# Attention and a top-1 expert layer on one core: seven batches instead of six through the sorted path, with the first sorted group moved into the last attention

**Profile.** One profiled execution on the slowest core, in us unless ns is written; L12 is line 12 of the kernel. 1 busy time (PEld: TensorE's weight loads), 2 busy tenths in 40 slices (PEclk: granted clock), 3 DMA queues, 4 the chain that ended last, 5 costly groups with the idle time before them and its releaser, 6 DMA issues.

```text
span 750.3 us, 15388 instructions
## 1 busy us (share of the span) xinstructions
PE 728.9 (97%) x5105; PEld 510.8 (68%) x5105; DVE 557.5 (74%) x1987; ACT 531.6 (71%) x1546; POOL 384.1 (51%) x687
## 2 busy tenths in 40 slices
PE   6999999999999999999999999999999999999993
PEld 5666676667666676667666676667666676666772
DVE  3877758886788758875888758875888868965884
ACT  4888858886688858886788858886788758855440
POOL 5676634555254624554354634553454624441876
PEclk9999999999999999999999999999999999999997
DMA  9997000000000000000000000000000153021511
GB/s 318 297 296 233 3 1 1 2 8 8 1 1 1 16 1 2 2 8 8 2 1 1 16 1 1 1 8 9 2 1 1 37 153 94 13 85 53 142 49 30
DMA packets 22654, 35.78 MB, mean 48 GB/s; under 512 B 2457, under 2 KB 13729, under 8 KB 22576
## 3 DMA queue, kind: packets, MB, share of 16 engines
q1 hardware_dynamic: 20528, 31.38, 14.5%
q0 software_dynamic: 1760, 3.17, 1.3%
q10 hardware_dynamic: 288, 0.26, 0.1%
HBM read 13.94 MB, written 21.31 MB: 47 GB/s over the span
## 4 chain that ended last, share of the span: by engine, by line
PE 92%; DVE 3%; POOL 1%; issue 1%; ACT 1%; DMA 1%; POOLq 0%; ACTq 0%; DVEq 0%
PE bank L568 21%; PE bank L575 20%; PE bank L583 19%; PE bank L545 10%; PE bank L546 8%; PE bank L547 8%; PE bank L599 1%; PE bank L837 1%; PE bank L809 1%; POOL out L520 1%; PE bank L774 1%; DMA wk_raw<-in_wkT 1%; DVE out_sb L1290 0%; PE bank L782 0%; DVE h_last L1297 0%
## 5 line engine op out<-in xcount | busy, mean ns | idle before, releaser
L454 POOL TENSOR_SCALAR probs<-probs,rsums 128x512 f32<-128x512 f32 (+3 forms) x512 | 267.2, 538 | 321.9 <-DVE rsums L1044 314.2
L1038 DVE CUSTOM_DVE_ANT_0 bank<-bank,mask 128x512 f32<-128x512 f32 (+3 forms) x512 | 246.7, 503 | 76.7 <-PE bank L568 76.4
L884 ACT ACTIVATE probs<-bank,negmax 128x512 f32<-128x512 f32 (+3 forms) x512 | 267.6, 532 | 28.9 <-DVE negmax L1038 28.7
L575 PE MATMUL bank<-ident,probs 128*128 128x128 f32 x1280 | 175.0, 275 | 1.7 <-POOL probs L454 1.0
L1052 DVE COPY pT<-bank 128x512 f32<-128x512 f32 (+1 forms) x192 | 123.5, 643 | 71.5 <-PE bank L575 71.5
L575 PEld LDWEIGHTS bank<-ident,probs 128*128 128x128 f32 x1280 | 145.5, 140 | 35.8 <-DVE pT L1052 14.5
L583 PE MATMUL bank<-pT,v_sb 128*64 128x512 f32 (+3 forms) x1024 | 152.0, 439 | 0.1
L583 PEld LDWEIGHTS bank<-pT,v_sb 128*64 128x64 f32 x1024 | 68.1, 136 | 77.5 <-issue 59.2
L890 ACT ACTIVATE pT<-bank 128x512 f32<-128x512 f32 (+2 forms) x192 | 94.2, 491 | 33.8 <-PE bank L575 30.2
L884 ACT ACTIVATION_READ_ACCUMULATOR probs<-bank,negmax 128x1 f32 x512 | 107.2, 209 | 0.0
L568 PE MATMUL bank<-k_hi,q_lo 64*128 64x512 f32 (+3 forms) x512 | 102.6, 397 | 2.2 <-DVE k_lo L1048 1.5
(11 more groups left out here) (171 smaller groups left out, 977.8 us busy)
## 6 DMA issues: line engine op xcount, KB each, us to landing
sorted_rows<-fill SPq DMA_DIRECT2D x1, 16770.0 KB, 62.8
w_tile<-in_experts SPq DMA_DIRECT2D x31, 192.5 KB, 2.5
xs<-sorted_rows SPq DMA_DIRECT2D x31, 64.5 KB, 1.9
xT<-in_xT SPq DMA_DIRECT2D x1, 1792.0 KB, 10.3
w_all<-in_experts SPq DMA_DIRECT2D x1, 1540.0 KB, 8.2
wv_raw<-in_wvT SPq DMA_DIRECT2D x1, 512.0 KB, 4.8
wo_raw<-in_wo SPq DMA_DIRECT2D x1, 512.0 KB, 11.7
out<-out_last SPq DMA_DIRECT2D x2, 256.0 KB
```

The lines of the kernel that those rows point to most:

```text
L454: pool.tensor_scalar(rows, rows, rsums[:, par, i, h:h + 1], 1.0, ALU.mult, ALU.mult).then_inc(normed, 1)
L575: last = pe.transpose(t_bank[t_no][:, n * P:(n + 1) * P], probs[:, par, h, at:at + P], ident[:, :])
L884: act.activation(probs[:, par, h, rows_of(i)], s_bank[slot][h][:, 0:w], ACT.Exp, scale=-1.0, bias=negmax[:, par, i, h:h + 1], accum_out=su ...
L1038: dve.tensor_tensor_reduce(out=s, in0=s, in1=mask[:, S - w:S], scale=-1.0, scalar=-MASKED, op0=ALU.add, op1=ALU.min, accum_out=negmax[:, p ...
```

**Old kernel.**

| what | us |
|---|---|
| median of three runs | 755.75 |
| the profiled execution's own time | 752.02 |
| its span in the profile | 750.3 |
| TensorE (PE) busy, of the span | 728.9 |
| VectorE (DVE) busy | 557.5 |
| ScalarE (ACT) busy | 531.6 |
| GpSimd (POOL) busy | 384.1 |

**Reference program.**

```python
x = L0_attn_x                                     # 8, 512, 128
q, k, v = (einsum('ntc,hdc->nhtd', x, w) for w in (w_q, w_k, w_v))   # 16 heads of 64
a = softmax(where(causal, -inf, einsum('nhtd,nhsd->nhts', q, k) * scale), axis=3)
y = einsum('nhts,nhsd->nthd', a, v).reshape(n, t, -1) @ w_o
x = layernorm(x + y)
idx = argmax(softmax(x @ Wg + bg), axis=-1)       # one of 8 experts for each row
h = gelu(einsum('th,ehi->tei', x, W1) + b1, approximate=False)
x = layernorm(x + take_along_axis(einsum('tei,eih->teh', h, W2) + b2, idx))
```

**Modification.** Only the last batch stays dense; seven are sorted, so the sorted tiles become 35, in 9 groups (the last of three). Batch 6's rows are ranked and sent within the last batch's attention, a step sooner than other batches' (`places_at`). The tile table is worked out twice: first, at the end of batch 6, for the first 16 tiles, which take only tiles that are already full; then, at the end of batch 7, for the other 19. The expert layer of groups 0 and 1 is woven into the end of the last attention on TensorE, ScalarE and VectorE, and the dense batch's work comes after group 4's start. The sum of the second residual is written over `xb`, `xsT` and `hT` keep two groups, and a Gelu of a small constant tile stands ahead of the first copy. At the start, GpSimd waits for `early_split` (VectorE's and ScalarE's split of the first inputs) before it copies `wv`, and TensorE does ten multiplications of the identity where it did eight. The core of the diff (sizes of buffers, the dropped index of the second dense batch and the arithmetic of the two table parts are left out):

```diff
-    DENSE = (B - 2, B - 1)
-    SORTED = (B - 2) * NT
+    DENSE = (B - 1,)
+    SORTED = (B - 1) * NT
     WORK = SORTED + E - 1
+    AHEAD = 4 * NT
     GROUPS = -(-WORK // NT)
...
+        def places_at(b):
+            return 4 if b == B - 1 else 5
...
-            sp.wait_ge(rows_sent, 16 * SORTED)
+            sp.wait_ge(rows_sent, 16 * (SORTED - NT))
             for n in range(RING // NT):
                 for k in group_tiles(n):
                     load_tile(n, k)
-            for n in range(RING // NT, GROUPS):
-                for k in group_tiles(n):
-                    load_rows(n, k)
             sp.wait_ge(k_psum, B * PAIRS)
             sp.dma_start(w_all[:, :, :], experts[0:E * P, :].rearrange("(e p) k -> p e k", p=P)).then_inc(experts_loaded, 16)
+            sp.wait_ge(rows_known, 2)
+            sp.wait_ge(rows_sent, 16 * SORTED)
             for n in range(RING // NT, GROUPS):
-                sp.wait_ge(y2_psum, n - RING // NT + 1)
-                sp.wait_ge(xb_ready, n - RING // NT + 1)
-                for k in group_tiles(n):
-                    load_weights(n, k)
-            for last, d in enumerate(DENSE):
-                sp.wait_ge(last_ready, last + 1)
-                sp.dma_start(out[d * S:(d + 1) * S, :].rearrange("(t p) c -> p t c", p=P), out_last[:, last, :, :]
-                             ).then_inc(last_stored, 16)
-            sp.wait_ge(last_stored, 32)
+                if n > RING // NT:
+                    sp.wait_ge(y2_psum, n - RING // NT + 1)
+                    sp.wait_ge(xb_ready, n - RING // NT + 1)
+                    for k in group_tiles(n):
+                        load_tile(n, k)
+                else:
+                    for k in group_tiles(n):
+                        load_rows(n, k)
+                    sp.wait_ge(y2_psum, 1)
+                    sp.wait_ge(xb_ready, 1)
+                    for k in group_tiles(n):
+                        load_weights(n, k)
...
+            pool.wait_ge(early_split, 3)
             pool.wait_ge(wv_loaded, 16)
...
                         if p == 3:
                             normalise(b - 1)
-                        if p == 6:
+                        if p == places_at(b) + 1:
                             send_rows(b - 1, (0, 1))
-                        if p == 7:
+                        if p == places_at(b) + 2:
                             send_rows(b - 1, (2, 3))
...
+            def last_rstd():
+                pool.wait_ge(last_step, 4)
+                pool.tensor_tensor(rstd_last[:, :], var_last[:, :], minus_half[:, :], ALU.pow).then_inc(rstd_last_ready, 1)
             second_rstd(0)
             for n in range(GROUPS):
                 send_out(n, slice(0, NT - 1))
-                if n == 4:
-                    last_rstd(0)
+                if n == 1:
+                    invert_deviation(B - 1)
+                if n == GROUPS - 2:
+                    last_rstd()
                 if n + 1 < GROUPS:
                     second_rstd(n + 1)
-                else:
-                    last_rstd(1)
                 send_out(n, slice(NT - 1, NT))
...
-            for n in range(8):
+            for n in range(10):
                 pe.matmul(s_bank[0][0][:, 0:P], ident[:, :], ident[:, :], start=True, stop=True)
...
-            top_transposes(last_g, PAIRS - 1)
-            next_transposes(last_g, PAIRS - 1)
-            last_transposes(last_g, PAIRS - 1)
-            pe.wait_ge(o_split, B * PAIRS - 1)
-            project_out(j_bank, range(PAIRS - 1))
...
+            top_transposes(last_g, PAIRS - 1)
+            pe.wait_ge(exp_ready, 8 * last_g + 6)
             transpose_rows(0)
+            pe.wait_ge(o_split, B * PAIRS - 2)
+            project_out(j_bank, range(0, 2))
+            next_transposes(last_g, PAIRS - 1)
+            first_layer(0)
+            last_transposes(last_g, PAIRS - 1)
+            transpose_rows(1)
+            second_layer(0)
             outputs_of(last_g, PAIRS - 1)
-            first_layer(0)
-            transpose_last(0)
-            transpose_chosen(0)
+            first_layer(1)
+            project_out(j_bank, range(2, 5))
+            second_layer(1)
+            transpose_rows(2)
+            project_out(j_bank, range(5, 6))
+            project_out(j_bank, range(6, 7))
             pe.wait_ge(o_split, B * PAIRS)
-            project_out(j_bank, range(PAIRS - 1, PAIRS))
+            project_out(j_bank, range(7, 8))
             add_inputs(j_bank, B - 1)
-            for n in range(1, GROUPS + 2):
+            first_layer(2)
+            transpose_rows(3)
+            pe.wait_ge(y_copied, B)
+            transpose_out()
+            second_layer(2)
+            first_layer(3)
+            transpose_rows(4)
+            second_layer(3)
+            first_layer(4)
+            transpose_last()
+            transpose_chosen()
+            all_first(0)
+            all_first(1)
+            spread(0)
+            spread(1)
+            for n in range(5, GROUPS + 1):
+                e = 2 * (n - 4)
                 if n < GROUPS:
                     transpose_rows(n)
-                if n == 4:
-                    transpose_last(1)
-                    transpose_chosen(1)
-                if n <= E:
-                    all_first(2 * n - 2)
-                    all_first(2 * n - 1)
-                if n == 1:
-                    pe.wait_ge(y_copied, B)
-                    pe.wait_ge(x1T_copied, 1)
-                    pe.wait_ge(chosenT_ready, 2)
-                    transpose_out()
-                if n <= GROUPS:
-                    second_layer(n - 1)
-                if n <= E:
-                    spread(2 * n - 2)
-                    spread(2 * n - 1)
+                if e < E:
+                    all_first(e)
+                    all_first(e + 1)
+                second_layer(n - 1)
+                if e < E:
+                    spread(e)
+                    spread(e + 1)
                 if n < GROUPS:
                     first_layer(n)
-                if n >= 2:
-                    all_second(2 * n - 4)
-                    all_second(2 * n - 3)
+                if e <= E:
+                    all_second(e - 2)
+                    all_second(e - 1)
...
+            tiles_3(last_g)
+            act.activation(warm[:, :], zeros[:, :], ACT.Gelu)
             copy_rows(0)
+            tiles_2(last_g)
+            gelus(0)
+            tiles_0(last_g)
+            copy_rows(1)
             round_o(last_g, PAIRS - 1)
-            copy_last(0)
-            copy_chosen(0)
+            gelus(1)
+            copy_rows(2)
             copy_y(j_bank, B)
-            gelus(0)
-            for n in range(1, GROUPS + 1):
-                if n < GROUPS:
-                    copy_rows(n)
-                if n == 4:
-                    copy_last(1)
-                    copy_chosen(1)
-                gelu_all(2 * n - 2)
-                gelu_all(2 * n - 1)
-                if n < GROUPS:
-                    gelus(n)
+            gelus(2)
+            copy_rows(3)
+            gelus(3)
+            copy_rows(4)
+            gelus(4)
+            copy_last()
+            copy_chosen()
+            gelu_all(0)
+            gelu_all(1)
+            for n in range(5, GROUPS):
+                e = 2 * (n - 4)
+                copy_rows(n)
+                if e < E:
+                    gelu_all(e)
+                    gelu_all(e + 1)
+                gelus(n)
...
-                    if p == 4:
+                    if p == places_at(b) - 1:
                         choose_rest(b - 1)
-                    if p == 5 and b - 1 not in DENSE:
+                    if p == places_at(b):
                         find_places(b - 1)
-                    if p == 5 and b - 1 in DENSE:
-                        normalise_last(b - 1)
-                if b == DENSE[0]:
-                    if p == 6:
-                        count_tiles()
-                    if p == 7:
-                        find_rows()
+                if b == B - 1 and p == 0:
+                    count_taken()
+                if b >= B - 2:
+                    if p == places_at(b) + 1:
+                        count_tiles(b - B + 2)
+                    if p == places_at(b) + 2:
+                        find_rows(b - B + 2)
...
             add_bias(0)
+            second_stats(0)
             split_o(last_g, PAIRS - 1)
             add_bias(1)
+            finish_rows(0)
+            second_stats(1)
+            add_bias(2)
+            finish_rows(1)
             copy_r(B - 1)
             first_stats(B - 1)
             moments(B - 1)
-            for n in range(1, GROUPS + 1):
-                if n == 6:
-                    finish_last(0)
+            second_stats(2)
+            normalise_last(B - 1)
+            finish_rows(2)
+            choose_first(B - 1)
+            choose_rest(B - 1)
+            add_bias(3)
+            second_stats(3)
+            add_bias(4)
+            mask_all(0)
+            mask_all(1)
```

(114 more changed lines are left out.)

169 lines of the change are left out of this document (87 added, 82 removed).

**Forecast.** GpSimd's output scatters were taken to set the end. In us, 6.1 - 12 + 2 + 1 - 1.5 = -4.4, with some 1 more for the dense store, about -5.5: 750 us predicted, range 743 to 756 us.

**After the run.** New time over old: 0.9886, so faster.

The changed kernel takes 745.79 us (median of 4 runs, 744.6 to 747.76) where the kernel before took 755.8 us (750.93 to 755.86, 4 runs); the ratio is 0.9886, with a 95% interval of 0.9841 to 0.9931. It is faster by about 1.1%.

What follows compares the result with a forecast made beforehand.

Steps and rivals of the forecast that it cites:

- Bound: Behind the last attention GpSimd's output scatters set the end; TensorE's loss of one dense batch matters only as scatters can use it.
- What the sorted batch costs: On GpSimd, four more scatters of 1.27 us and one power of 1.06 us, 6.1 us; 2 us of new gaps.
- new gaps: In the chain of groups 1 to 3, short of work behind the last batch's VectorE steps: 2 us estimated.
- First scatter: Group 0 is done inside the last attention, so GpSimd's first output scatter comes at 682 us, 12 us sooner.
- Last batch's steps: The table and the scatters added to the last batch's steps cost 1 us.
- End of the span: No dense store is left at the very end: some 1 us gained.
- Start: Subtraction overlapping GpSimd's copy falls from 1.39 to about 0.7 us, clock may rise a little sooner: 1.5 us gained.
- Sum and chances: Whole kernel about 5.5 us faster; chances 0.33 faster by over 1%, 0.60 within 1%, 0.07 slower by over 1%.

**Why the prediction was right, and which sizes were off.**

The kernel became 1.1% faster, and the main cause is that its output scatters start sooner: the first one 14.0 us earlier in the traces (679.79 and not 693.77 us). With the seven sorted batches and the new start kept, but the first two groups put back behind the last attention on every engine, the kernel took 756.75 us and not 745.79 us, slower than before by 0.45%. The second cause is the start, worth 0.47% (0.27 to 0.67%): put alone into the kernel before, it gave a ratio of 0.9953.

- **Bound.** I had said that GpSimd's scatters set the end and that TensorE's relief counts only as far as they can use it. It holds: with half the dense batch left out the changed kernel's chain from first to last scatter shrank from 57.65 to 57.44 us; with eight scatters left out besides, to 50.42 us.
- **What the sorted batch costs.** Forecast were 6.1 us for four more scatters and a power, and 2 us of new gaps, 8.1 us in all. The chain grew from 49.64 to 57.65 us, 8.0 us. That the sum fits is luck in part: there were no new gaps (before and after, two waits of 1.17 and 1.28 us are all that is longer than 0.4 us). In their place stands a term that I had left out, the power for the last batch's residual, 1.06 us, which the change moves in between the scatters, and under 1 us of instructions that took longer. With that power ahead of the first scatter, in the kernel with the groups put back, the chain was 1.07 us shorter (56.58 us).
- **First scatter.** I put it at 682 us, 5.4 us behind the start of the last weighing of values as it stood before (676.63 us), 12 us sooner. That distance is 5.42 us in the changed kernel and was 17.14 us: this term was right. But the scatter is at 679.79 us, 14.0 us sooner, since the last weighing itself moved up by 2.3 us. Of these, 2.0 us come from a step that I had put at nothing: five of seven output projections now stand behind that weighing and not ahead of it.
- **Last batch's steps.** Forecast 1 us, measured 1.1 us in that batch, 0.9 us of it where ten small operations of the tile table in a row (2.4 us) hold up the masks and TensorE waits 1.21 us and not 0.30 us. Outside it, which I had not counted, 0.9 us are lost bit by bit over the first 55 of the 64 steps and 0.4 us regained at the end of batch 6, 1.65 us in all; the cause of the slow loss is open.
- **End of the span.** I gave 1 us for the dense store that is no longer last; from the last scatter's start to the end it was 6.9 us and is 6.5 us, 0.4 us.
- **Start.** I took 1.5 us from one trace, with the subtraction stretched to 1.39 us. The two traces give 1.9 us, but over many runs it is worth 3.5 us by the ratio, and 2.85 us by the medians. The price of the old start varies: the first weighing of values began at 27.57, 28.92 and 30.24 us in three traces that have it, and between 25.44 and 26.30 us in six with the new one. In the dearest, the changed kernel with the old start put back, TensorE was at 1.2 GHz from 9.1 to 19.2 us, and it was 4.5 us behind. That was missed, as one trace of before can't show it.
- **Sum and chances.** Forecast was a fall of 5.5 us; the spans give 6.4 us, made up of 1.9 us for the start, 1.65 us lost, 2.0 us for the order ahead of the last weighing, 11.7 us for the early group, 8.0 us lost in the chain and 0.4 us at the end. The ratio 0.9886 gives 8.6 us. 750 us stood in the forecast against 745.79 us, inside 743 to 756 us. But I held "within 1%" likeliest (0.60), and the ratio came out beyond it, with an interval (0.9841 to 0.9931) that reaches to both sides of 1%.
- **The parts.** The early group alone, in the kernel before, gave 0.9946. With the seventh batch sorted as well, and still the old start, it was 0.9925, and those intervals overlap (0.9913 to 0.9979 and 0.99 to 0.9949). So how much the seventh sorted batch adds to the early group isn't shown. Without the early group it costs: sorted batch and new start together gave 1.0045, the new start alone 0.9953, which leaves about 0.9% for the batch (1.0045 / 0.9953 = 1.009, an estimate). A likely reason, not tested by itself: the early group alone leaves TensorE's work up to 737.40 us and lets the scatters wait 11.7 us in all, and sorting a batch more moves work from TensorE to GpSimd.

**What to carry to other kernels.**

When a chain on a slow engine ends last, ask first when it starts: an early first item is worth its whole lead, as long as the other engines keep it supplied: in the kernel before, with the early group alone, 12.35 us of lead became 3.4 us at the last scatter, as the scatters waited 11.7 us in between. A sum that fits says little of its terms, so its terms are counted one by one, waits and instructions apart. To tell whether an item of such a chain costs its length, take one out that hides nothing; leaving out eight scatters that covered VectorE's work shortened the chain by 0.9 us, and leaving out eight others, with TensorE relieved, by 7.0 us. A start in which two engines race for the first inputs needs many runs, or a trace of a bad one, before it can be priced.

**What the runs showed of the hardware that was not expected.**

- Two instructions of VectorE and GpSimd that overlapped here by chance differ in who pays, decided by as little as 0.03 us: VectorE's subtraction took 1.55 us where GpSimd began 0.03 us ahead, and 0.69 us where VectorE began 0.05 us ahead, with 1.55 us for GpSimd's copy.
- The granted clock in the rows can be 1.00 while the multiplications go at the pace of the lower level. In the kernel before it stands at 1.00 for the stretch from 7.7 to 10.4 us, though the multiplications of 512 columns start 0.43 us apart there, as they do in the changed kernel with the old start at a granted clock of 0.50, and 0.23 us apart later:

```profile
7.70:10.40 2.70, 2.67 (x6) 1.84 (x6) 0.35 (x1) 0.60 (x1) 2.70 (x2) 1.00 1.04 402
```

- After waits of 0.93, 0.60 and 1.98 us between 688 and 694.6 us, the last for the last batch's choice, the changed kernel's mean granted clock from 695 to 705 us is 0.83, and its first multiplications for all experts took 3.51 us for four and not 1.88 us:

```profile
694.58 0.70 PE L807 MATMUL bank<-ident,chosen_last 128*8 128x128 f32 x4 [1.98 <-DVE chosen_last L1151]
695.08 3.51 PE L817 MATMUL bank<-x1T_last,w_all 128*128 128x512 f32 x4
...
699.56 1.88 PE L817 MATMUL bank<-x1T_last,w_all 128*128 128x512 f32 x4
```
